# Shared expert tiles at the head of each job, and another order of work in the first job

## The diff under test

The two shared tiles of each job become its tiles 0 and 1 (tile 1 the merged one) and the 44 routed tiles follow. A job's routing weights are now wanted at its tile 2, so their product is laid two slots later. In the first job the routing steps are spread over slots 0 to 7 after three steps ahead of slot 0, the weight rows come at slot 7, the next job's preparation starts at slot 9 in place of 7, and the low halves of the weights move to later slots. Its logits are made after the variance, in a bank of their own; ScalarE squares before it copies; the first high halves of the weights and the low half of the first input are made on VectorE. TensorE multiplies a zeroed part of `xh` ahead of and between its first steps.

```diff
+SHARED_TILES, MERGED = 2, 1
-LOWS = {1: 1, 5: 2, 6: 3, **{QUAD * (c - 2): c for c in range(4, QUADS)}}
+LOWS = {1: 1, 7: 2, 9: 3, 11: 4, 13: 5, **{QUAD * (c - 2): c for c in range(6, QUADS)}}
-EXTRA = {"first job": 11, ...
+EXTRA = {"first job": 13, ...
-ROUTED = {0: 5}
-for _slot, _part in enumerate(LAST_PARTS):
+FIRST_PARTS = ((3, 7), (7, 9), (9, 12), (12, 14), (14, 17), (17, 18), (18, 20), (20, 23))
+ROUTED = {0: 7}
+for _slot, _part in enumerate(FIRST_PARTS):
     put(PREPARE, _slot, 0, ROUTE, *_part, False)
...
-        ROUTED[_j] = next(s for s in range(_j * TILES - 4, 0, -1) if s not in TAKEN and
+        ROUTED[_j] = next(s for s in range(_j * TILES - 2, 0, -1) if s not in TAKEN and
...
-    _at = max(SPLITS[_j - 1] + 3, ROUTED[_j - 1] - 10, 7, MIXED_AT[_blk] + 2 if _layer else 0)
+    _at = max(SPLITS[_j - 1] + 3, ROUTED[_j - 1] - 10, 9, MIXED_AT[_blk] + 2 if _layer else 0)
...
 def downs_at(slot):
-        return {6: (0,), 7: (1,), 8: (2, 3), 9: (4,), 10: (5, 6), 11: (7, 8)}.get(slot, ())
+        return {3: (0,), 4: (1,), 8: (2,), 9: (3, 4), 10: (5, 6), 11: (7, 8)}.get(slot, ())
...
 def routed_before(tile):
-    return j * ROUTED_TILES + min(i, ROUTED_TILES)
+    return j * ROUTED_TILES + max(i - SHARED_TILES, 0)
...
 # TensorE
+            def keep_warm(count):
+                for _ in range(count):
+                    mm(SPREAD, xh[:, 3 * BLK:3 * BLK + P], xh[:, 3 * BLK:4 * BLK])
...
-                    variance(dst, sq)
-                    for t in range(SUB):
-                        i = mm(dst[:, BLK // 2 + ...], cent[:, t * P:(t + 1) * P], gate_w_sb[:, :])
+                    i = variance(dst, sq)
+                    if j:
+                        i = logit_products(dst)
...
             def down(t):
-                if i < ROUTED_TILES:
+                if i >= SHARED_TILES:
                     pe.wait_ge(s_hid, routed_before(t) + 1)
...
-            for step in FIRST_STEPS:
-                if step == VAR:
-                    pe.wait_ge(s_gate_w, 16 * 3)
-                prepare(0, step)
+            pe.wait_ge(s_zeros, 1)
+            keep_warm(7)
+            pe.wait_ge(s_centre, 16)
+            prepare(0, MEAN)
+            keep_warm(2)
+            pe.wait_ge(s_const, 2)
+            prepare(0, VAR)
+            pe.wait_ge(s_gate_w, 16 * 3)
+            dst = free_bank(("logits", 0))
+            pe.wait_ge(s_cent, 1)
+            logit_products(dst).then_inc(s_logits, 1)
+            keep_warm(3)
+            prepare(0, SCALE)
+            keep_warm(7)
...
 # ScalarE
-                    act.activation(cent[:, :], bank[:, at(("mean", j)), :], ACT.Copy).then_inc(s_cent, 1)
-                    act.activation(sq[:, :], bank[:, at(("mean", j)), :], ACT.Square).then_inc(s_sq, 1)
+                    if j:
+                        (copy, then square, as before)
+                    else:
+                        (square, then copy)
...
-            high_halves(0)
...
 # VectorE
-            dve.wait_ge(s_x[0], 16)
+            dve.memset(xh[:, 3 * BLK:], 0.0).then_inc(s_zeros, 1)
             dve.wait_ge(s_gate_w, 16 * 3)
             dve.wait_ge(s_const, 3)
+            first_highs()
+            low_halves(0)
             prepare(0, SCALE)
-            low_halves(0)
+            first_split()
+            prepare(0, ROUTE, 0, 3)
...
 # GpSimd
-                if i == 0:
+                if i == SHARED_TILES:
                     pool.wait_ge(s_rw, j + 1)
...
-            prepare(0, SPLIT)
...
-                if t % TILES < ROUTED_TILES:
+                if t % TILES >= SHARED_TILES:
                     hidden(t)
```

More of the change, by code:

```diff
@@ L69 @@
         IN_MACRO[macro_start(_m) + _s] = (_m, _s, _n)
-EXTRA = {"first job": 11, "first block": 54, "first decays": 64, "last job": LAST_SLOT + 9}
+EXTRA = {"first job": 13, "first block": 54, "first decays": 64, "last job": LAST_SLOT + 9}
 GAPS = sorted([*range(16, 54, 5), *range(58, FIRST_SLOT, 4), *map(macro_start, range(MACROS))])
@@ L215 @@
         put(PREPARE, _at, _j, ROUTE, *_part, not all(k in NO_PORT for k in range(*_part)))
-    assert _laid[-1][0] < ROUTED[_j] < _j * TILES - 2
+    assert _laid[-1][0] < ROUTED[_j] < _j * TILES
 def downs_at(slot):
@@ L315, in macaron @@
             "logits_stored", "tanh_ready", "score_ready", "rows_spread", "weight_rows"))
+        s_zeros = sem("zeros_set")
+        s_logits, s_first_high = sem("first_logits"), sem("first_highs_made")
         s_vec, s_pass = sem("vector_chain"), sem("passed")
@@ L353, in job_products @@
         def job_products(j, step):
+            if j == 0 and step == SCALE:
+                product(("logits", 0), s_lst, 1)
             for at, name, read, count in ((MEAN, "mean", s_sq, j + 1),
-                                          (VAR, "var", s_lst, j + 1),
+                                          (VAR, "var", s_lst if j else s_v, j + 1),
                                           (SCALE, "spread", s_xn, j + 1),
@@ L373, in macaron @@
         for t in range(SLOTS):
-            if t % TILES < TILES - 1:
+            if t % TILES != MERGED:
                 product(("g", t), s_silu, t + 1)
@@ L506, in spread_rstd, with logit_products @@
                 return i
+            def logit_products(dst):
+                for t in range(SUB):
+                    i = mm(dst[:, BLK // 2 + t * EXPERTS:BLK // 2 + (t + 1) * EXPERTS], cent[:, t * P:(t + 1) * P],
+                           gate_w_sb[:, :])
+                return i
+            def keep_warm(count):
+                for _ in range(count):
+                    mm(SPREAD, xh[:, 3 * BLK:3 * BLK + P], xh[:, 3 * BLK:4 * BLK])
             def prepare(j, step, *part):
@@ L514, in prepare @@
                     pe.wait_ge(s_sq, j + 1)
-                    variance(dst, sq)
-                    for t in range(SUB):
-                        i = mm(dst[:, BLK // 2 + t * EXPERTS:BLK // 2 + (t + 1) * EXPERTS], cent[:, t * P:(t + 1) * P],
-                               gate_w_sb[:, :])
+                    i = variance(dst, sq)
+                    if j:
+                        i = logit_products(dst)
                     i.then_inc(s_var, 1)
@@ L569, in gate_up @@
                     pe.wait_ge(s_xlo, j + 1)
-                for w, name, ready in ((wg, "g", s_g), (wu, "u", s_u))[0:2 if i < TILES - 1 else 1]:
+                for w, name, ready in ((wg, "g", s_g), (wu, "u", s_u))[0:2 if i != MERGED else 1]:
                     dst = free_bank((name, t))
@@ L584, in down @@
                     pe.wait_ge(s_xadd, j)
-                rows = slice(0 if i < TILES - 1 else P // 2, P)
+                rows = slice(0 if i != MERGED else P // 2, P)
                 mm(Y_FFN, wd[rows, i * P:(i + 1) * P], hid[rows, t % H_RING * BLK:(t % H_RING + 1) * BLK],
@@ L652, in store_logits @@
             def store_logits(j):
-                act.activation(logits[:, :], bank[:, at(("var", j)), BLK // 2:BLK // 2 + NE], ACT.Copy, scale=0.5)\
+                if j == 0:
+                    act.wait_ge(s_logits, 1)
+                act.activation(logits[:, :], bank[:, at(("var" if j else "logits", j)), BLK // 2:BLK // 2 + NE], ACT.Copy, scale=0.5)\
                     .then_inc(s_lst, 1)
@@ L660, in prepare @@
                         act.wait_ge(s_xlo, j)
-                    act.activation(cent[:, :], bank[:, at(("mean", j)), :], ACT.Copy).then_inc(s_cent, 1)
-                    act.activation(sq[:, :], bank[:, at(("mean", j)), :], ACT.Square).then_inc(s_sq, 1)
+                    if j:
+                        act.activation(cent[:, :], bank[:, at(("mean", j)), :], ACT.Copy).then_inc(s_cent, 1)
+                        act.activation(sq[:, :], bank[:, at(("mean", j)), :], ACT.Square).then_inc(s_sq, 1)
+                    else:
+                        act.activation(sq[:, :], bank[:, at(("mean", j)), :], ACT.Square).then_inc(s_sq, 1)
+                        act.activation(cent[:, :], bank[:, at(("mean", j)), :], ACT.Copy).then_inc(s_cent, 1)
                 if step == VAR:
@@ L679, in prepare @@
                         act.activation(score[:, cols], logits[:, cols], ACT.Tanh, scale=f_rstd[:, t:t + 1]).then_inc(s_tanh, 1)
+                    if j == 0:
+                        prepare(0, SPLIT)
                     act.wait_ge(s_tanh, SUB * (j + 1))
@@ L756, in silu @@
                     act.wait_ge(s_prod, t - S_RING + 1)
-                to, of = (slice(0, P), slice(0, P)) if t % TILES < TILES - 1 else (slice(P // 2, P), slice(0, P // 2))
+                to, of = (slice(0, P), slice(0, P)) if t % TILES != MERGED else (slice(P // 2, P), slice(0, P // 2))
                 act.activation(silu_g[to, t % S_RING * BLK:(t % S_RING + 1) * BLK], bank[of, at(("g", t)), :], ACT.Silu,
@@ L912, in prod @@
                 j, i = divmod(t, TILES)
-                both = i == TILES - 1
+                both = i == MERGED
                 rows = slice(P // 2 if both else 0, P)
@@ L916, in prod @@
                 if not both:
```

(35 more changed lines are left out.)

## The computation

```python
x = x + 0.5 * ffn(layernorm(x))
x = x + mixer(layernorm(x))
x = x + 0.5 * ffn(layernorm(x))

def ffn(x):                                   # 64 experts of inner size 88, 2 shared (176 rows)
    scores = sigmoid(x @ gate_w.T)            # routing: 4 of 8 groups, then 8 of 64 experts
    rw = weights_of_top8(scores + gate_bias)  # normalised, times 2.5, zero elsewhere
    routed = einsum('eth,te->th', all_experts(silu(x @ Wg.T) * (x @ Wu.T)) @ Wd.T, rw)
    return routed + silu(x @ Sg.T) * (x @ Su.T) @ Sd.T
```

## Baseline

| what | before |
|---|---|
| median of 3 runs | 2007.21 us (2006.14 to 2010.03) |
| the profiled execution | 2010.34 us, span 2008.5 us |
| TensorE busy | 1916.1 us, 95% of the span |
| VectorE busy | 1673.4 us, 83% |
| GpSimd busy | 1633.2 us, 81% |
| ScalarE busy | 1241.0 us, 62% |
| TensorE in the chain that ended last | 40% of the span |

### Profiler output for the unedited kernel

One profiled execution on the slowest core, in us unless ns is written; L12 is line 12 of the kernel. 1 busy time (PEld: TensorE's weight loads), 2 busy tenths in 40 slices (PEclk: granted clock), 3 DMA queues, 4 the chain that ended last, 5 costly groups with the idle time before them and its releaser, 6 DMA issues.

```text
span 2008.5 us, 25684 instructions
## 1 busy us (share of the span) xinstructions
PE 1916.1 (95%) x7888; PEld 816.3 (41%) x7888; DVE 1673.4 (83%) x2553; ACT 1241.0 (62%) x1867; POOL 1633.2 (81%) x1623
## 2 busy tenths in 40 slices
PE   7999899999999999999999999999999999999999
PEld 3444333444334443343434433444344334334444
DVE  4645898899999998899999999899998989997533
ACT  4435667666776676676766766666667666664322
POOL 3646788898888899888988999788898898988454
PEclk9999999999999999999999999999999999999999
DMA  6001110210020002100110012000200120010000
GB/s 244 0 1 35 40 22 22 60 31 19 22 61 27 21 22 56 40 22 16 45 50 22 22 33 57 27 22 22 67 23 16 32 64 27 22 32 6 1 6 6
DMA packets 43338, 68.46 MB, mean 34 GB/s; under 512 B 13632, under 2 KB 14400, under 8 KB 42816
## 3 DMA queue, kind: packets, MB, share of 16 engines
q1 hardware_dynamic: 43200, 66.82, 11.6%
HBM read 45.80 MB, written 4.19 MB: 25 GB/s over the span
## 4 chain that ended last, share of the span: by engine, by line
PE 40%; DVE 12%; issue 7%; POOL 5%; ACT 5%; SPq 3%; DMA 0%; DVEq 0%; ACTq 0%; POOLq 0%
PE bank L488 40%; DVE arena L949 3%; DVE bank L939 3%; POOL arena L1060 2%; DVE hid L920 2%; POOL hid L1049 2%; DVE route L836 2%; ACT arena L750 2%; SPq L444 2%; SPq L439 1%; ACT L783 1%; ACT silu_g L758 1%; SPq L455 0%; ACT L799 0%; DMA arena<-bc_rows 0%
## 5 line engine op out<-in xcount | busy, mean ns | idle before, releaser
L1049 POOL TENSOR_TENSOR hid<-hid,rw 128x512 f32<-128x512 f32 x704 | 895.8, 1285 | 167.6 <-DVE hid L920 127.1
L758 ACT ACTIVATE silu_g<-bank 128x512 f32<-128x512 f32 x736 | 426.7, 596 | 623.6 <-PE bank L488 620.5
L488 PE MATMUL bank<-hid,wd 128*128 128x512 f32 x1472 | 759.0, 599 | 15.6 <-DVE x L929 8.0
L1060 POOL TENSOR_TENSOR arena<-arena 128x512 f32<-128x512 f32 x512 | 653.1, 1277 | 114.5 <-DVE arena L949 41.6
L920 DVE SCALAR_TENSOR_TENSOR hid<-bank,silu_g 128x512 f32<-128x512 f32 x736 | 488.2, 680 | 253.5 <-PE bank L488 150.7
L488 PE MATMUL bank<-xh,wu_high 128*128 128x512 f16 x1440 | 431.0, 381 | 40.7 <-DVE hid L920 39.1
L488 PE MATMUL bank<-xh,wg_high 128*128 128x512 f16 x1472 | 442.0, 382 | 16.2 <-ACT silu_g L758 12.6
L939 DVE TENSOR_TENSOR bank<-bank,arena 128x512 f32<-128x512 f32 x512 | 354.7, 693 | 25.4 <-PE bank L488 19.1
L488 PEld LDWEIGHTS bank<-hid,wd 128*128 128x128 f32 x1472 | 271.5, 190 | 158.1 <-issue 53.3
L949 DVE TENSOR_TENSOR_SCAN arena<-arena,carry,bank 128x512 f32<-128x512 f32 x256 | 327.7, 1280 | 9.0
L750 ACT ACTIVATE arena<-arena,a_neg 128x512 f32<-128x512 f32 x512 | 327.4, 710 | 1.4
(11 more groups left out here) (102 smaller groups left out, 847.7 us busy)
## 6 DMA issues: line engine op xcount, KB each, us to landing
arena<-bc_rows SPq DMA_DIRECT2D x512, 64.0 KB, 2.0
arena<-m_sq SPq DMA_DIRECT2D x128, 64.0 KB, 2.0
arena<-m_cent SPq DMA_DIRECT2D x128, 64.0 KB, 2.0
arena<-weights_in SPq DMA_DIRECT2D x11, 512.0 KB, 11.3
wd<-wd_in SPq DMA_DIRECT2D x2, 1472.0 KB, 12.4
bc_rows<-bc_sb SPq DMA_DIRECT2D x8, 256.0 KB, 2.2
out<-x SPq DMA_DIRECT2D x8, 256.0 KB, 2.1
x<-x_in SPq DMA_DIRECT2D x1, 1792.0 KB, 20.0
```

Of the source, the lines that this page charges most:

```text
L488: return pe.matmul(dst, lhsT, rhs, start=start, stop=stop)
L758: act.activation(silu_g[to, t % S_RING * BLK:(t % S_RING + 1) * BLK], bank[of, at(("g", t)), :], ACT.Silu, scale=1.0 / WS).then_inc(s_silu, 1)
L1049: pool.tensor_tensor(h, h, rw[:, j % 2 * BLK:(j % 2 + 1) * BLK], ALU.mult).then_inc(s_hid, 1)
L1060: pool.tensor_tensor(s, s, c_row[u % C_RING], ALU.mult).then_inc(s_term, 1)
```

## Measured

Run time stayed within half a per cent, up by 0.18%.

The changed kernel took 2012.57 us (median of 20 runs, 2009.41 to 2014.69) against 2008.72 us (20 runs, 2006.14 to 2011.61) before: ratio 1.0018, 95% interval 1.0011 to 1.0025. It is slower by 0.18%, where 0.4% faster was forecast. A repeat beside the experiments gave 2012.23 us, ratio 1.0013 (1.0004 to 1.0022).

What follows compares the result with a forecast made beforehand. Where the change acts, the serial layernorm, then VectorE's routing chain were the bound, not TensorE. Tile 0 4.4 us earlier and routing rows 3.5 us earlier gave about 8.5 us by tile 12; forecast 2000.0 us, range 1996.0 to 2004.0.

Steps and rivals of the forecast that it cites:

- The start: First job: shorter layernorm and warm clock start tile 0 near 13.8 us, tile 12 near 46 us, about 8.5 us gained.
- Later slots hang on it in order, so it should reach the end: Slots after tile 12: they follow in order, so the gain of about 8.5 us should last to the kernel's end.
- allowed 1 us for it: Middle: shared tiles at a job's head and preparation two slots later can shift waits either way; 1 us lost allowed.
- The way to the other side that was named: At 15 job boundaries, last two down products wait for GpSimd; 0.9 us each leaves 2012 us; slower overall given 0.06.
- The end: Last tile now passes GpSimd (1.3 us), mostly hidden by TensorE's queue of down products, 3.79 us.

## Afterwards

### Why the prediction was wrong

**The start (right).** The forecast, by a shorter layernorm and a warm clock, had tile 0 at 13.8 us and tile 12 at 46 us, 8.5 us earlier. The first trace of the changed kernel has 14.72 and 47.43 us, the six later traces of the same first job 12.95 to 13.82 and 45.94 to 46.77 us. The products of zero did raise the clock (the variance took 1.02 us, not 1.84). One fall of the clock sets the first trace apart: TensorE waited 0.90 us for GpSimd's reciprocal root, the clock fell (0.83 in the mean from 10 to 20 us), and the next product, which spreads it, took 2.07 us; in the other six it took 1.16 us. Put alone on the old tile order and the old slots, the new first job took 2000.9 us against 2007.4: the start is worth 6.4 us at the end.

**"Later slots hang on it in order, so it should reach the end" (the step that failed).** It holds only if the later slots hold the same work. The forecast took the preparation to move by two slots, and allowed 1 us for it, without looking where each step would land. The routing product's deadline feeds tables that place the means, scales and parts of the mixer of the later jobs, and these allow only certain slots. For three jobs the scaling of the input went eight slots later, from before the boundary between two jobs to the third slot behind it, where VectorE also has two scans and the x update in its queue. These three late placements are the main cause of the measured loss: with the whole change kept, and only the three routing products that set them put back to their slots of before, the kernel took 2002.9 us instead of 2012.2, a gain of 9.3 us, where 1 us was allowed. With only these three moved, in a kernel that was 0.38% faster than before, all but 0.10% of the gain was lost (5.6 us).

**How the loss is made (open in part).** TensorE's waits for the scaled input (a job's centred input, which VectorE multiplies by the spread reciprocal root) went from none to 7.0 us in four places, up to 2.2 us long; without the three placements they were 0.9 us, and all of TensorE's waits between 490 and 930 us fell from 20.3 to 16.3 us. Clock comes on top, and is the smaller part: the mean granted clock was 0.9941 with the three placements and 0.9962 without, which is 4.2 us of a 2010 us run at most, and executions with the same mean clock of 0.996 still lie about 7 us apart (2009.6 and 2010.2 against 2002.7 to 2003.4 us). In the repeat of the change, 4.5 us of the loss stay at the head of job 4 and 4.2 us at job 7; at job 6, with the longest of the waits, only 0.3 us. At jobs 4 and 7 the three placements move steps of the mixer as well, at job 6 none. So it is shown that these placements make the loss; that the wait for the scaled input makes it, and not the moved mixer, is not. In the change, TensorE went to half clock behind a wait of 1.98 us at 907.3 us and made eight products in 3.4 us, where the kernel without the three placements made twelve. The Trainium skill describes waits between bursts of products after which the array runs cold again (TensorE: Matmul & The Clock Gate, section HAM oscillation — how this bites in real kernels); there they are waits of some 3 to 5 us for DMA, and in this trace a wait of 1.98 us for VectorE stood ahead of the fall.

**The way to the other side that was named (wrong mechanism).** The forecast feared 0.9 us at each of 15 boundaries, because the last down products now wait for GpSimd, and put the time at 2012 us then. That this is nearly the measured time is chance: the waits for the x update rose from 8.0 to 9.4 us only. With shared tiles first but all slots as before they were 14.5 us, and the kernel was still fast (2000.4 us): against the new first job alone they rose by 6.6 us, while the waits for GpSimd's hidden rows fell by 4.3 and those for VectorE's by 2.3 us.

**The end (right).** From the last silu to the last x update it takes 4.08 us instead of 3.63: 0.45 us for the last tile's way through GpSimd.

**What stays open.** With shared tiles last in every job but the first, all the new slots together cost little in the sum (2002.0 us, 1.1 us above the new first job alone), though its trace shows waits for the scaled input at jobs 4 and 7 (1.2 us each, not 2.0) and loses 3.4 us of its lead up to the head of job 4; it wins that back in later jobs, and the changed kernel doesn't. So the three placements are shown as the cause only with shared tiles first. Why the other order recovers was read from no single wait. Which of the steps that the three placements move makes the loss stays open too: no run moved the scale and left the mixer in place. Nor is the whole loss in the three: they explain 5.6 us alone and 9.3 us within the change, so they and the other late slots don't simply add.

### What to carry to other kernels

When a schedule is made by tables, a moved deadline is a change to the whole program: list which steps land in which slots before and after, and look at every step that crosses into a slot where its engine already has its longest queue. A short step that frees a shared buffer is a candidate to go ahead of such a queue; that was not tried here. And when a gain at the start doesn't arrive, compare the times of one recurring instruction in the two traces: it shows the job in which the lead is lost, where busy shares show nothing. Look, too, where the clock fell in either trace, and whether a lost lead comes back: the longest of the new waits, 2.2 us, left a loss of only 0.3 us.

### What the runs showed of the hardware

The same wait does not always bring a slower clock. The changed kernel's wait of 1.98 us up to 523.35 us was followed by full speed in its first trace, and in its repeat the same wait, up to 522.21 us, by a stretch mostly at half clock (stretch, its length, busy us and products of TensorE, weight loads, VectorE, ScalarE, GpSimd, granted clock, DMA):

```profile
523.35:526.55 3.20, 3.20 (x13) 1.47 (x14) 2.21 (x5) 2.31 (x3) 2.25 (x3) 1.00 0.24 78
```

```profile
522.21:525.41 3.20, 3.20 (x8) 1.36 (x9) 1.58 (x4) 2.31 (x3) 1.65 (x3) 0.61 0.27 82
```

With the three placements moved late in an otherwise fast kernel it fell there as well (a wait of 1.97 us up to 520.80 us, then a granted clock of 0.57 from 520.80 to 524.00 us). So this one program gives the price of a fall: the four slots from there on took 12.05 us without it and 13.74 us with it, 1.7 us more. At the start it is the same: 0.90 us of waiting was followed by a fall in one execution of the changed kernel, and 1.24 us by none in another.

Executions of one program differ in their mean granted clock, and their times go with it: the kernel with the new first job alone took 1994.76 us at 0.998 and 2002.21 us at 0.995.
